# Low parts ahead of weight splits on GpSimd, and a reordered tail, in a fused attention and FFN kernel

### Which function is being tuned?

```python
def attn(x, w_qkv, w_o):                      # x already layer-normed
    q, k, v = split(x @ w_qkv)                # 32 query heads, 8 key/value heads
    scores = einsum('bqhgd,bkhd->bhgqk', q, k) * D ** -0.5
    bias = -slope[head] * sqrt(max(pos_q - pos_k, 0)), -inf where pos_q < pos_k
    out = einsum('bhgqk,bkhd->bqhgd', softmax(scores + bias), v)
    return out @ w_o                          # 4096 x 512

def ffn(x, weight, bias, centroids, assignments):   # x already layer-normed
    hits = softmax(x @ centroids.T / 0.1) > 0.01    # 64 clusters
    query_sel = any(hits, axis=1)
    row_sel = any(hits, axis=0)[assignments]
    return where(query_sel[:, None] & row_sel[None, :], x @ weight.T + bias, 0)

x = x + attn(layernorm(x), w_qkv, w_o)
x = x + ffn(layernorm(x), ffn_weight, ffn_bias, centroids, assignments)
```

### What was edited?

On GpSimd, in the second unit of a group, chunks 1, 2 and 3 of the low parts are made before the split of the weight slice that they stood behind, and the fetch that follows the second split moves with it. In units 2, 30 and 31 the four layer-norm transposes, which stood as two and two, become one, two, and the fourth after the first output projection, on TensorE and in the same order on ScalarE and VectorE. In unit 31 two biases are added to the scores before the cluster hits, which they followed. In the tail GpSimd makes the low parts of chunks 0 and 1 ahead of a sum of scores, and two additions with the FFN bias take other places; SyncE's queue sends out chunk 2 before the second scores come in; one dense product is cut in two halves around a transpose.

```diff
@@ -302,6 +302,12 @@
         def is_second(u):
             return isinstance(u, int) and u == 1
 
+        def ln_tiles_at(u, i):
+
+            if u < 2:
+                return {4: (0, 1), 5: (2, 3)}.get(i, ())
+            return {4: (0,), 5: (1, 2), PROJ_OUTS: (3,)}.get(i, ())
+
         def score_bank(u, i):
 
             return FIRST_SC[i] if is_first(u) else SC[i % 2]
@@ -547,8 +553,18 @@
             turn_rest(UNITS - 3)
             turn_second(UNITS - 3)
             unit(UNITS - 2)
-            turn_v(UNITS - 1)
-            turn_first(UNITS - 1)
+            last = UNITS - 1
+            turn_v(last)
+            scores_out(last, 0)
+            scores_in(last, 0)
+            scores_out(last, 1)
+            turn_out(last, 0)
+            turn_out(last, 1)
+            turn_in(last, 0)
+            turn_in(last, 1)
+            turn_out(last, 2)
+            scores_in(last, 1)
+            turn_in(last, 2)
             for t, n in STORES:
                 sp.wait_ge(final, t + n)
                 sp.dma_start(out[t * P:(t + n) * P, :].rearrange("(t p) d -> p t d", p=P),
@@ -671,13 +687,15 @@
                 sum_scores(u, 0)
 
                 pool.wait_ge(wo_mm, g * (4 * QUADS) + 4)
-                for h in range(HPG):
+                split_o(g, 0)
+                load_after(g, NC)
+                pT_lo_part(u + 1, 0)
+                sum_scores(u, 1)
+                for h in range(1, HPG):
+                    pT_lo_part(u + 1, h)
                     split_o(g, h)
-                    if h < 2:
-                        load_after(g, NC + h)
-                    pT_lo_part(u + 1, h)
-                    if h == 0:
-                        sum_scores(u, 1)
+                    if h == 1:
+                        load_after(g, NC + 1)
                 pool.wait_ge(raw_split, g * (2 * NC) + 2 * NC)
                 pool.sem_inc(wo_ready, 1)
                 pT_lo_part(u + 1, 4)
@@ -756,14 +774,14 @@
             for j in range(TPQ):
                 with_bias(0, j)
             plain_body(UNITS - 1)
-            for j in range(TPQ):
-                if j == TPQ - 1:
-                    pT_lo_part(UNITS, 2)
-                with_bias(1, j)
-                if 0 < j < TPQ - 1:
-                    pT_lo_part(UNITS, j - 1)
-                if j == 1:
-                    sum_scores(UNITS - 1, 1)
+            with_bias(1, 0)
+            with_bias(1, 1)
+            pT_lo_part(UNITS, 0)
+            pT_lo_part(UNITS, 1)
+            sum_scores(UNITS - 1, 1)
+            with_bias(1, 2)
+            pT_lo_part(UNITS, 2)
+            with_bias(1, 3)
             for p in range(2, QUADS):
                 for j in range(TPQ):
                     with_bias(p, j)
@@ -910,9 +928,11 @@
                     if L is not None and i < PROJ_OUTS:
                         if i == 2:
                             ln_root(L)
-                        if i >= 4:
-                            ln_hi(L, 2 * i - 8, quad)
-                            ln_hi(L, 2 * i - 7, quad)
+                        for j in ln_tiles_at(u, i):
+                            ln_hi(L, j, quad)
+                if L is not None:
+                    for j in ln_tiles_at(u, PROJ_OUTS):
+                        ln_hi(L, j, quad)
                 if attn:
                     oT_hi_part(u, 2)
                     oT_hi_part(u, 3)
@@ -1258,8 +1278,8 @@
                         else:
                             if i == 4:
                                 ln_apply(L, 3, source, t_u)
-                            ln_lo(L, 2 * i - 8, quad)
-                            ln_lo(L, 2 * i - 7, quad)
+                            for j in ln_tiles_at(u, i):
+                                ln_lo(L, j, quad)
                 if is_first(u):
                     turn_scores(u, 0)
                     add_bias(u, 0)
@@ -1286,10 +1309,12 @@
                 add_out(u, 1)
                 if p is not None:
                     cluster_bias(p)
+                    if p == 1:
+                        add_bias(u, 0)
+                        add_bias(u, 1)
                     cluster_hits(p)
                 if p == 0:
                     dense_part(p, source, 0)
-                if p is not None:
                     add_bias(u, 0)
                     add_bias(u, 1)
                 if p == 0:
@@ -1651,8 +1676,8 @@
                     if L is not None and PROJ_OUTS > i >= 4:
                         if attn and i == 4:
                             pe.wait_ge(scores_biased, u * BIASED - 1)
-                        ln_transpose(L, 2 * i - 8)
-                        ln_transpose(L, 2 * i - 7)
+                        for j in ln_tiles_at(u, i):
+                            ln_transpose(L, j)
                 if attn:
                     if proj:
                         pe.wait_ge(qk_lo_done, u * 5 + 4)
@@ -1740,10 +1768,11 @@
             pe.wait_ge(dense_out, TPQ + FFN_TAIL)
             apply_v(u, 0)
             pe.wait_ge(scores_biased, u * BIASED - 1)
-            dense(1, 3)
+            dense(1, 3, (0, 1))
             pe.wait_ge(cl_exp_done, 3)
             apply_v(u, 1)
             transpose_probs(u, 3)
+            dense(1, 3, (2, 3))
             apply_v(u, 2)
             transpose_probs(u, 4)
             apply_v(u, 3)
```

### Where does the old version spend its time?

The page is one execution under the profiler, slowest core; times in us unless marked ns, Lnnn a source line. Parts: engine busy times, 40 slices in busy tenths (PEclk is TensorE's granted clock), DMA queues, the critical chain, the costliest instruction groups (busy, mean ns, idle before and its releaser), DMA issues.

```text
span 1251.4 us, 20683 instructions
## 1 busy us (share of the span) xinstructions
PE 1229.4 (98%) x5880; PEld 1030.7 (82%) x5880; DVE 712.9 (57%) x1638; ACT 753.8 (60%) x2171; POOL 578.8 (46%) x512
## 2 busy tenths in 40 slices
PE   8899999999999999999999999999999999999998
PEld 7688888888888888888888888888888888888877
DVE  7567545555555555555555555555545555567677
ACT  4866565666555656665556566655565666556543
POOL 3532646326453556336463465436463364334223
PEclk9899999999999999999999999999999999999999
DMA  6543445444553444434444454444454454623203
GB/s 202 164 140 125 148 149 173 146 134 151 159 166 119 159 160 151 159 126 159 153 155 137 143 176 151 151 134 158 140 171 142 134 173 135 195 85 116 78 27 135
DMA packets 209563, 180.72 MB, mean 144 GB/s; under 512 B 12096, under 2 KB 162368, under 8 KB 209536
## 3 DMA queue, kind: packets, MB, share of 16 engines
q1 hardware_dynamic: 205504, 167.55, 40.9%
q0 software_dynamic: 4032, 12.85, 3.4%
HBM read 101.45 MB, written 78.91 MB: 144 GB/s over the span
## 4 chain that ended last, share of the span: by engine, by line
PE 81%; issue 6%; POOL 5%; ACT 3%; DVE 2%; DMA 2%; POOLq 0%; SPq 0%; DVEq 0%
PE ps L1453 79%; POOL wo_lo L586 2%; POOL ring L627 1%; POOL vT L635 1%; PE ps L1473 1%; POOL wo_hi L584 1%; DMA prob<-turned_s 0%; ACT prob L827 0%; PE ps L1483 0%; PE ps L1577 0%; DMA acc<-in_L_attn_hidden_states 0%; POOL raw L595 0%; DMA vT<-turned_s 0%; ACT vT L827 0%; ACT prob L840 0%
## 5 line engine op out<-in xcount | busy, mean ns | idle before, releaser
L1453 PE MATMUL ps<-xnT,wqkv_hi 128*128 (+2 forms) x1560 | 481.6, 390 | 3.3 <-DVE qT_lo L1074 3.3
L627 POOL TENSOR_TENSOR ring<-ring_whole,pT_hi 128x512 fp32r<-128x512 f32 x189 | 244.3, 1295 | 396.8 <-ACT pT_hi L818 395.4
L1453 PEld LDWEIGHTS ps<-xnT,wqkv_hi 128*128 128x128 f32 x1560 | 291.1, 189 | 62.2 <-DVE qT_lo L1074 3.7
L1453 PE MATMUL ps<-xnT,wqkv_lo 128*128 (+1 forms) x780 | 303.6, 389 | 0.0
L827 ACT ACTIVATE prob<-prob,negmax 128x256 f32<-128x256 f32 (+1 forms) x384 | 176.7, 462 | 155.9 <-DVE negmax L1151 125.2
L1453 PE MATMUL ps<-wo_hi,oT_hi 128*128 128x512 f32 x512 | 199.9, 391 | 0.0
L1453 PE MATMUL ps<-wo_lo,oT_hi 128*128 128x512 f32 x512 | 199.6, 390 | 0.0
L1453 PE MATMUL ps<-wo_hi,oT_lo 128*128 128x512 f32 x512 | 199.2, 389 | 0.0
L818 ACT ACTIVATE pT_hi<-ring_whole 128x512 fp32r<-128x512 f32 x189 | 117.9, 624 | 116.4 <-DMA ring_whole<-turned 62.7
L1128 DVE TENSOR_TENSOR acc<-ps,acc 128x512 f32 (+1 forms) x128 | 88.4, 690 | 156.9 <-PE ps L1453 156.9
L840 ACT ACTIVATE prob<-prob,rinv 128x256 f32<-128x256 f32 (+1 forms) x384 | 150.1, 463 | 38.7 <-DVE rinv L1157 38.7
(11 more groups left out here) (157 smaller groups left out, 1742.6 us busy)
## 6 DMA issues: line engine op xcount, KB each, us to landing
turned<-ring_whole SPq DMA_DIRECT2D x189, 256.0 KB, 2.1
ring_whole<-turned SPq DMA_DIRECT2D x189, 256.0 KB, 2.9
turned_v<-vT SPq DMA_DIRECT2D x32, 256.0 KB, 2.0
turned_s<-prob SPq DMA_DIRECT2D x32, 256.0 KB, 2.0
prob<-turned_s SPq DMA_DIRECT2D x32, 256.0 KB, 2.8
turned_s<-vT SPq DMA_DIRECT2D x32, 256.0 KB, 2.0
vT<-turned_s SPq DMA_DIRECT2D x32, 256.0 KB, 3.9
vT<-turned_v SPq DMA_DIRECT2D x31, 256.0 KB, 2.7
```

Source lines behind the costliest of these rows:

```text
L627: pool.tensor_tensor(ring_slot(c), whole_slot(c), pT_hi[:, c % 2, :].bitcast(F32), ALU.subtract).then_inc(pT_lo_done, 1)
L1453: ins = pe.matmul(dst, l, r, start=start and m == 0, stop=stop and m == n - 1)
```

### How long did it take before?

| what | before |
|---|---|
| time, median of 3 runs | 1250.92 us (1250.74 to 1251.03) |
| span of the profiled execution | 1251.4 us |
| time of the profiled execution | 1253.09 us |
| TensorE matmul busy (PE) | 1229.4 us, 98% |
| ScalarE busy (ACT) | 753.8 us, 60% |
| VectorE busy (DVE) | 712.9 us, 57% |
| GpSimd busy (POOL) | 578.8 us, 46% |
| chain that ended last, by engine | PE 81%, issue 6%, POOL 5%, ACT 3%, DVE 2%, DMA 2% |
| low part of a chunk on GpSimd (line 627) | 189 times, 1295 ns each |

### What was predicted before the run?

TensorE, busy 98% of the span, was taken to bound the kernel, so changes in its waits set the time: 4.5 + 2.7 + 1.9 - 2.4 = 6.7 us off, 1250.9 to 1244.2 us, range 1241.8 to 1247.8.

### What happened to the run time?

New time over old: 0.9963, so close to no change.

The changed kernel takes 1246.49 us (median of 11 runs, 1245.39 to 1249.14) against 1251.55 us for the kernel before in the same comparison (11 runs, 1249.84 to 1253.48): ratio 0.9963, 95% interval 0.9954 to 0.9971, so 0.37% faster, some 5 us. The profiled executions took 1246.43 and 1253.09 us, with spans of 1244.8 and 1251.4 us; this pair lies 6.6 us apart, more than the medians.

The account below looks back on a forecast made before the run.

Parts of the forecast that it names:

- seven waits in the groups, 0.64 us each, 4.5 in all: Weight groups: TensorE's seven waits for a GpSimd low part, one per group, go when low parts precede splits; 4.5 us off.
- the last split ends later, but no new wait: Weight groups: the last split ends one low part (1.29 us) later, but none then precedes the ready signal; no new wait.
- The way to slower that was feared: Output projection: second weight fetch 1.3 us later delays the last split, 1.5 us in each of seven groups; about 1254; slower 0.03.
- the layer norm gives 1.9 and takes 0.8 in each of three units, 2.4: Units 2, 30, 31: scaled-tile waits of 1.3 and 0.6 us go; new waits of about 0.8 each before keys' scores, 2.4 on.
- the tail's waits of 1.7 and 1.0 go, 2.7 together: Tail: the 1.7 us wait for chunk 1's low part and the 1.0 us wait for biased scores go, 2.7 off.

### Why was the prediction right, and where it was not?

The forecast was 1244.2 us, 6.7 off; measured 1246.49, 5.06 off by the medians (3.6 to 5.8 by the interval of the ratio), inside the range, 1241.8 to 1247.8. The sum was somewhat too large.

**The main cause.** TensorE sets the time, and in six of the seven weight groups that the change reaches it waited for a low part that stood behind a weight split on GpSimd. With the low parts put ahead of the splits, and nothing else changed, the stretch from the first weight split of group 1 to that of group 7 fell from 858.06 to 853.52 us, as it did with the whole change (853.54), and the kernel took 1249.1 us, 2.1 to 4.5 us under before. The tail's changes alone took it to 1251.18, 0.5 to 2.9 under. In the profiles the tail up to its last chunk fell from 31.89 to 28.84 us with the whole change. These two are the gain; the spread of the layer-norm transposes took some of it back.

**Step: "seven waits in the groups, 0.64 us each, 4.5 in all."** The six groups gave 4.5, but that the number agrees is luck, made by two errors that cancel. The list of waits had eight, and all but the longest were taken as those of the groups. By stretch of the kernel before, from the start to 94 us and from 150 to 1060 us, they are:

```profile
PE ps L1453 <- POOL ring L627: 1.6, 1, 1.6
...
PE ps L1453 <- POOL ring L627: 2.9, 6, 0.5
```

One of 1.6 us is in unit 1, which the change does not touch; it is still there after. The other six, of groups 1 to 6, are 0.49 us each as listed but cost 0.75: with the wait the chunk's first matmul started 0.87 us after the one ahead of it (347.07 to 347.94) where 0.23 is usual, and the second came 0.34 later (348.28), not 0.23; 0.64 and 0.11 make 0.75. Group 7 had no listed wait for a low part at all.

**Step: "the last split ends later, but no new wait."** True in groups 1 to 6 and wrong in group 7, a miss of 0.9 us. The timeline of the changed kernel in group 7:

```profile
1061.84 1.30 POOL L643 TENSOR_TENSOR ring<-ring_whole,pT_hi 128x512 fp32r<-128x512 f32 x1 [1.16 <-ACT pT_hi L836]
...
1063.82 1.28 POOL L602 TENSOR_TENSOR wo_lo<-raw,wo_hi 128x512 fp32r<-128x512 f32 x1
...
1064.38 0.39 PE L1478 MATMUL ps<-pT_hi,v_lo 128*128 128x512 f32 x1
...
1065.20 0.50 PE L1478 MATMUL ps<-wo_hi,oT_hi 128*128 128x512 f32 x1 [0.44 <-POOLq L700]
```

GpSimd sits idle for 1.16 us until the high part of chunk 3 is there, because the last split, which was ready to run, now stands behind that chunk. The weights are signalled late and the output projection starts 0.82 us after the matmul ahead of it instead of 0.23, and the one behind it 0.34 (not 0.23) later: 0.7 lost. Why chunk 3 comes so late in group 7 is open. Before, the last split filled the same gap:

```profile
1066.47 0.63 ACT L818 ACTIVATE pT_hi<-ring_whole 128x512 fp32r<-128x512 f32 x1 [2.19 <-DMA ring_whole<-turned]
1066.53 1.29 POOL L586 TENSOR_TENSOR wo_lo<-raw,wo_hi 128x512 fp32r<-128x512 f32 x1
1067.79 1.30 POOL L627 TENSOR_TENSOR ring<-ring_whole,pT_hi 128x512 fp32r<-128x512 f32 x1
```

What group 7 had to win was 0.4 us (its chunk 1 started 0.51 us after the matmul ahead of it and the next one 0.34 later, not 0.23 each), so it ended 0.3 worse (51.06 us against 50.74) where 0.64 better was counted: 0.9 us of the sum. The size varies: with the order of low parts changed alone the same wait was 0.79 us and the group 0.7 longer, and with the whole change but the transposes in pairs 0.3 and 0.15. The way to slower that was feared, a last split held up in every group by its later fetch, did not appear: groups 1 to 6 have no wait at the output projection, and in group 7 the last split starts right behind chunk 3.

**Step: "the layer norm gives 1.9 and takes 0.8 in each of three units, 2.4."** The mechanism held, and its net, 0.5 us on, was too small: the spread costs some 1.4 us, a miss as large as that of group 7. The waits of 1.3 and 0.6 for a scaled tile went; the new ones before the keys' scores are 1.26, 0.76 and 0.76, 2.8 in all. Unit 2's is the one above 0.8: VectorE first finished two earlier tiles and an addition. And each wait costs more than its listed length: over units 30 and 31 the same matmuls took 71.73 us where before took 70.39, 1.3 more, while unit 2 came out even within 0.1. Five executions without the spread took 70.4 to 70.5 there. With the transposes back in pairs the new waits were gone and the old ones back at 1.7 us, and the kernel took 1245.98 us, 6.4 under the kernel before beside it, where the whole change was 5.1 under its own: the right way, and too near to tell.

**Step: "the tail's waits of 1.7 and 1.0 go, 2.7 together."** The size was near, the reading half right. The wait for the biased scores went. The one for the low part of chunk 1 went and left one of 0.65 for chunk 2, as this timeline of the changed kernel shows:

```profile
1188.95 0.62 ACT L836 ACTIVATE pT_hi<-ring_whole 128x512 fp32r<-128x512 f32 x1
...
1189.64 1.29 POOL L643 TENSOR_TENSOR ring<-ring_whole,pT_hi 128x512 fp32r<-128x512 f32 x1 [0.95 <-ACT pT_hi L836]
...
1190.98 0.49 PE L1478 MATMUL ps<-pT_hi,v_hi 128*128 128x512 f32 x1 [0.65 <-POOL ring L643]
```

ScalarE makes that high part only after the exponentials of the second scores. Two small waits (0.4 and 0.3) shrank as well, which the forecast left out, and the tail's share came to 3.0 us: 31.89 to 28.84 us between the same two instructions, late in unit 31 and ahead of the tail's last chunk, and 29.28 with the tail's changes alone.

With these sizes the sum is 4.5 - 0.3 - 1.4 + 3.0 = 5.8 us. It is measured on the profiled pair, so it restates how far those two lie apart once the 0.75 us of their start is taken off; the medians have 5.06, with 3.6 to 5.8 by the interval. The rest, up to 1 us, stays open: executions of one kernel spread over some 3.6 us.

### What carries over to other kernels?

When an engine that is not the bottleneck does two jobs in turn, moving one item ahead moves the wait to the next items unless the rest follow: with one chunk ahead the kernel took 1251.84 us against 1252.39, no gain clear of noise, and with three 1249.1. Look at both sides of such a swap: the job that was moved back may have filled the time in which the other's input was not there yet, and that shows in the one period where the input is late. A list of waits by line has to be cut by stretches before it is divided by the number of periods. And a stretch between two instructions that both kernels have, taken in every profile at hand, prices a change that the times cannot tell: five profiles gave 70.4 to 70.5 us for units 30 and 31, and the one with the spread 71.73.

### What did the runs show of the hardware?

A listed wait understates what it costs TensorE: 0.49 us idle cost 0.75 us, counted by the starts of the matmuls, and six such waits 4.52 us between the first weight splits of groups 1 and 7, of which 2.9 were idle time of TensorE and 1.6 were counted as busy. The first matmul after a wait took 0.50 us, not 0.39.

The low part of a 128x512 chunk took 1295 ns on GpSimd, a subtraction of the same shape on VectorE 678 (oT_lo in the page before), 1.9 times less. The Trainium skill, GPSIMD Engine Reference, section "Performance versus the Vector engine", has a float32 add of 2048 columns 1.96 times slower on GpSimd; these rows agree nearly, 1.91 at 512 columns.

TensorE's granted clock differed between executions in places where its work did not. The columns are the stretch, its length, busy time and count of PE, PEld, DVE, ACT and POOL, the granted clock, DMA share and GB/s. The kernel with the changes of the tail alone:

```profile
1220.00:1225.00 5.00, 4.90 (x37) 4.56 (x36) 3.34 (x10) 4.08 (x13) 0.00 (x0) 0.88 0.01 2
1225.00:1230.00 5.00, 5.00 (x19) 3.73 (x18) 2.72 (x8) 3.04 (x12) 1.06 (x1) 0.78 0.00 0
```

and the kernel before:

```profile
1220.00:1225.00 5.00, 4.89 (x43) 4.55 (x41) 3.97 (x9) 4.09 (x10) 0.00 (x0) 1.00 0.00 0
1225.00:1230.00 5.00, 5.00 (x28) 4.13 (x27) 2.88 (x10) 2.14 (x14) 0.00 (x0) 1.00 0.01 2
```

The first had the lower level (1.2 of 2.4 GHz) for part of the time, 0.12 x 5 + 0.22 x 5 = 1.7 us of full clock gone, although TensorE was as busy there as in the other, and in the 15 us ahead. Its last matmul then came 1.1 us later than the matmuls ahead of the dip would have it (45.45 us from the last chunk's transposes, where before had 44.38), so a single span can hide that much of a change. A dip need not cost anything: with the order of low parts changed alone the clock fell too (0.95 and 0.71 in 1170 to 1180 us), the 1.7 us wait for a low part behind it was gone, and the tail up to its last chunk took 31.86 us against 31.89. For this reason stretches, and not spans, were compared.
